# Factorization tower on one core: chunk 0 copied in pieces, a second rows buffer, tower weights loaded later, seven unread matmuls

**Trace summary.** The page is one execution under the profiler, slowest core; times in us unless marked ns, Lnnn a source line. Parts: engine busy times, 40 slices in busy tenths (PEclk is TensorE's granted clock), DMA queues, the critical chain, the costliest instruction groups (busy, mean ns, idle before and its releaser), DMA issues.

```text
span 671.1 us, 7079 instructions
## 1 busy us (share of the span) xinstructions
PE 627.0 (93%) x1848; PEld 348.5 (52%) x1848; DVE 461.0 (69%) x432; ACT 244.1 (36%) x298; POOL 493.3 (74%) x324
## 2 busy tenths in 40 slices
PE   0078999999999999999999999999999999999998
PEld 0025464656555564646555565646465555656346
DVE  2255786959595976869594968778595949686510
ACT  1121432515251524426152515334261525252231
POOL 6434897969788887879697888888796979557042
PEclk9988999999999999999999999999999999999998
DMA  7674553626364555536264646446262646450000
GB/s 256 174 222 140 191 163 121 193 79 194 121 209 142 195 156 179 168 87 210 83 207 125 209 142 195 156 167 180 91 201 75 202 142 210 139 188 0 0 1 0
DMA packets 76807, 99.18 MB, mean 148 GB/s; under 512 B 28117, under 2 KB 31317, under 8 KB 76544
## 3 DMA queue, kind: packets, MB, share of 16 engines
q1 hardware_dynamic: 69378, 93.30, 42.7%
q10 hardware_dynamic: 2302, 4.52, 2.0%
q0 software_dynamic: 5120, 1.29, 1.9%
HBM read 97.80 MB, written 5.47 MB: 154 GB/s over the span
## 4 chain that ended last, share of the span: by engine, by line
PE 88%; issue 6%; POOL 5%; POOLq 0%; ACT 0%; DVE 0%
PE acc L677 84%; POOL gathered_x L399 4%; PE top_acc L719 1%; POOL z_lo L408 1%; PE top_acc L696 1%; PE top_acc L699 1%; PE top_acc L695 1%; POOLq L394 0%; PE acc L724 0%; ACT x_tiles L588 0%; DVE y_sb L527 0%; PE x_same L695 0%; PE acc L695 0%; PE acc L696 0%; PE x_same L696 0%
## 5 line engine op out<-in xcount | busy, mean ns | idle before, releaser
L677 PE MATMUL acc<-z,w_raw 128*128 128x512 f32 (+1 forms) x928 | 423.9, 597 | 35.4 <-DVE z L472 35.4
L472 DVE TENSOR_TENSOR z<-x_tiles,h 128x1024 f32<-128x1024 f32 x320 | 369.5, 1218 | 122.1 <-ACT h L555 99.8
L408 POOL TENSOR_TENSOR z_lo<-z,z_hi 128x1024 fp32r<-128x1024 f32 x144 | 339.1, 2389 | 87.3 <-ACT z_hi L541 87.2
L677 PEld LDWEIGHTS acc<-z,w_raw 128*128 128x128 f32 (+1 forms) x928 | 177.4, 191 | 210.6 <-issue 191.8
L541 ACT ACTIVATE z_hi<-z 128x1024 fp32r<-128x1024 f32 x144 | 152.2, 1058 | 141.9 <-DVE z L472 138.9
L399 POOL DMA_INDIRECT gathered_x<-table_dram,rows_now x160 | 151.3, 946 | 69.1 <-issue 69.1
L677 PE MATMUL acc<-z_hi,w_lo 128*128 128x512 f32 x288 | 164.9, 572 | 5.1 <-POOL z_lo L408 5.1
L677 PE MATMUL acc<-z_lo,w_hi 128*128 128x512 f32 x288 | 115.3, 401 | 0.0
L555 ACT ACTIVATE h<-acc,bias 64x512 f32<-64x512 f32 x64 | 41.4, 647 | 196.2 <-PE acc L677 195.3
L472 DVE TENSOR_TENSOR z<-x_tiles,x_same 117x1024 f32<-117x1024 f32 x64 | 67.1, 1085 | 55.8 <-DMA x_tiles<-x_scratch 39.1
L677 PE MATMUL acc<-z_hi,w_hi 128*128 128x512 f32 x256 | 102.1, 399 | 0.0
(11 more groups left out here) (38 smaller groups left out, 44.9 us busy)
## 6 DMA issues: line engine op xcount, KB each, us to landing
x_tiles<-x_scratch SPq DMA_DIRECT2D x64, 512.0 KB, 5.1
x_tiles<-x_scratch SPq DMA_DIRECT2D x32, 1024.0 KB, 5.3
x_tiles<-x_scratch SPq DMA_DIRECT2D x16, 768.0 KB, 7.8
x_tiles<-x_scratch SPq DMA_DIRECT2D x32, 128.0 KB, 6.8
x_scratch<-x_scratch SPq DMA_DIRECT2D x16, 234.0 KB
x_same_in<-x_scratch SPq DMA_DIRECT2D x48, 78.0 KB
gathered_x<-table_dram,rows_now POOLq DMA_INDIRECT x160, 2.3
w_raw<-w_dram ACTq DMA_DIRECT2D x2, 1280.0 KB, 7.7
```

The lines of the kernel that those rows point to most:

```text
L408: nc.gpsimd.tensor_tensor(z_lo[0:k, q, 0:n, :], z[0:k, s, 0:n, :], z_hi[0:k, q, 0:n, :].bitcast(F32), ALU.subtract)\
L472: nc.vector.tensor_tensor(z[0:k, s, 0:n, :], in0, h.unsqueeze(1).broadcast_to([k, n, COLS]), ALU.mult).then_inc(z_ready, 1)
L677: final = nc.tensor.matmul(acc[layer][:, :], w, of, start=(first and t == j and u == 0), stop=(last and t == j + n - 1 and u == len(parts) ...
```

**Starting point.**

- median of 3 runs: 675.09 us (674.06 to 675.12)
- profiled execution, its own time: 672.91 us
- its span: 671.1 us
- busy: TensorE / GpSimd / VectorE / ScalarE: 93% / 74% / 69% / 36%
- TensorE busy in 0 to 30, 30 to 40, 40 to 50, 50 to 60, 60 to 70 us: 0, 7.23, 5.63, 10.00, 7.08 us
- TensorE busy in 70 to 110, 110 to 150, 150 to 190 us: 39.54, 40.00, 40.00 us
- granted clock in 30 to 40, 40 to 50, 50 to 60, 60 to 70 us: 1.00, 0.77, 0.89, 0.83
- TensorE's waits in all: for `z`, for `z_lo`, for the tower's activations: 35.4, 5.1, 1.3 us

**Reference program.**

```python
e = jnp.stack([tbl_0[ids[:, 0]], ..., tbl_38[ids[:, 38]]], axis=1)   # 512 x 39 x 16
# _L0_rec_ref(x=e, ...), F0 = 39, S = 128:
for i, S in enumerate(LAYER_SIZES):
    Fk = h.shape[1]
    Wr = Ws[i].reshape(F0, Fk, S)
    out = relu(einsum('bfd,bgd,fgs->bsd', x, h, Wr) + bs[i][None, :, None])
    if i != n_layers - 1:
        h, direct = (out[:, :S // 2], out[:, S // 2:])
    else:
        direct = out
    outs.append(direct)
z = sum(concatenate(outs, axis=1), axis=-1)
h = concatenate([z, dense_ctx], axis=1)
h = maximum(h @ W_top1 + b_top1, 0.0)
h = maximum(h @ W_top2 + b_top2, 0.0)
y = h @ W_top3
```

**Modification.** The ranges of gathers that are written together become four (4, 3, 2 and 1 gathers), each with a semaphore of its own. In chunk 0 ScalarE's queue copies each of them as soon as it is written, and ScalarE's queue loads the three blocks of `x_same_in`, while SyncE's queue loads the tiles; of chunk 0's tiles the last eight (of the 20) are loaded after chunk 1's rows are written. The buffer of gathered rows and the buffer of row numbers are doubled, so that chunk 1 is gathered without waiting for chunk 0's writes, and GpSimd's loop is unrolled by two. ScalarE places `x_same` of chunk 0 ahead of its splits of the weights, and VectorE makes layer 0's products ahead of its own. The seven loads of the tower's weights go out after ScalarE's work on chunk 0. TensorE runs five matmuls that nobody reads ahead of chunk 0's layer 0, and two behind it.

```diff
--- before.py
+++ after.py
@@ -58,7 +58,7 @@
 
 
 
-GATHERED = [(0, 5), (5, GATHERS - 1), (GATHERS - 1, GATHERS)]
+GATHERED = [(0, 4), (4, 7), (7, GATHERS - 1), (GATHERS - 1, GATHERS)]
 
 
 def gathered_in(g):
@@ -68,6 +68,8 @@
 
 GATHERS_AT = {14: GATHERS}
 RING = 8
+
+WARM_BEFORE, WARM_BETWEEN = 5, 2
 SPLIT_RING = 5
 
 
@@ -185,15 +187,14 @@
         return ctx.enter_context(nc.semaphore(name))
 
     with ctx:
-        WRITES = 16 * len(GATHERED)
         COPIES = 16 * 2
 
         x_scratch = nc.dram_tensor("x_scratch", [CHUNKS, X_ROWS, COLS], F32, kind="Internal")
 
-        ids_sb = sb("ids_sb", [128, CHUNKS * GATHERS], I32)
+        ids_sb = sb("ids_sb", [128, (CHUNKS + 1) * GATHERS], I32)
         bases_sb = sb("bases_sb", [128, GATHERS], I32)
-        rows_now = sb("rows_now", [128, GATHERS], I32)
-        gathered_x = sb("gathered_x", [128, GATHERS, DIM])
+        rows_now = sb("rows_now", [128, 2, GATHERS], I32)
+        gathered_x = sb("gathered_x", [128, 2, GATHERS, DIM])
 
 
         w_raw = {0: sb("w0_raw", [PAIR_ROWS, TILES0, SIZE]), 1: sb("w1_raw", [128, TILES, SIZE]),
@@ -249,10 +250,11 @@
 
         ids_loaded = sem("ids_loaded")
         x_gathered = [sem(f"x_gathered{p}") for p in range(len(GATHERED))]
-        scratch_written = sem("scratch_written")
+        scratch_written = [sem(f"scratch_written{p}") for p in range(len(GATHERED))]
         x_same_loaded = sem("x_same_loaded")
         x_same_ready = sem("x_same_ready")
         scratch_copied = sem("scratch_copied")
+        first_copied = sem("first_copied")
         doubles_loaded = [sem(f"doubles_loaded{p}") for p in range(len(PARTS0))]
         last_loaded = sem("last_loaded")
         singles_loaded = [sem(f"singles_loaded{p}") for p in range(len(PIECE_AT))]
@@ -292,6 +294,22 @@
 
             return i * SPLITS + splits(earlier(g, run) + [GROUPS[g]])
 
+        def repeated(n, f0, f1):
+
+            first, more = x_scratch[n, f0:f0 + 1, :], x_scratch[n, FIELDS + f0:FIELDS + f0 + 1, :]
+            src = bass.AP(first.tensor, first.offset, [[COLS, f1 - f0], [0, ROWS_COPIED], [1, COLS]])
+            dst = bass.AP(more.tensor, more.offset,
+                          [[COLS, f1 - f0], [FIELDS * COLS, ROWS_COPIED], [1, COLS]])
+            return dst, src
+
+        def rest(n):
+            whole = FIELDS * (1 + ROWS_COPIED)
+            return x_scratch[n, whole:X_ROWS, :], x_scratch[n, 0:X_ROWS - whole, :]
+
+        def same_block(n, k):
+            row = SAME_AT[k]
+            return x_same_in[FIELDS * k:FIELDS * (k + 1), :], x_scratch[n, row:row + FIELDS, :]
+
         block = ctx.enter_context(nc.Block())
 
         @block.sync
@@ -303,23 +321,18 @@
                     if g1 < GATHERS:
                         x_c = x_scratch[c.n, PER * g0:PER * g1, :].rearrange(
                             "(g f) (r d) -> (f r) g d", f=PER, d=DIM)
-                        sp.dma_start(x_c, gathered_x[:, g0:g1, :]).then_inc(scratch_written, 16)
+                        sp.dma_start(x_c, gathered_x[:, c.parity, g0:g1, :]).then_inc(scratch_written[p], 16)
                     else:
                         x_c = x_scratch[c.n, PER * g0:FIELDS, :].rearrange("f (r d) -> (f r) d", d=DIM)
-                        sp.dma_start(x_c, gathered_x[0:LAST, g0, :]).then_inc(scratch_written, 16)
+                        sp.dma_start(x_c, gathered_x[0:LAST, c.parity, g0, :]).then_inc(scratch_written[p], 16)
 
             def copy_scratch(c):
 
-                sp.wait_ge(scratch_written, c.n * WRITES + WRITES)
-                first, more = x_scratch[c.n, 0:1, :], x_scratch[c.n, FIELDS:FIELDS + 1, :]
-                src = bass.AP(first.tensor, first.offset, [[COLS, FIELDS], [0, ROWS_COPIED], [1, COLS]])
-                dst = bass.AP(more.tensor, more.offset,
-                              [[COLS, FIELDS], [FIELDS * COLS, ROWS_COPIED], [1, COLS]])
-                sp.dma_start(dst, src).then_inc(scratch_copied, 16)
-                whole = FIELDS * (1 + ROWS_COPIED)
-                sp.dma_start(x_scratch[c.n, whole:X_ROWS, :], x_scratch[c.n, 0:X_ROWS - whole, :])\
-                    .then_inc(scratch_copied, 16)
-                sp.wait_ge(scratch_copied, c.n * COPIES + COPIES)
+                for p in range(len(GATHERED)):
+                    sp.wait_ge(scratch_written[p], c.n * 16 + 16)
+                sp.dma_start(*repeated(c.n, 0, FIELDS)).then_inc(scratch_copied, 16)
+                sp.dma_start(*rest(c.n)).then_inc(scratch_copied, 16)
+                sp.wait_ge(scratch_copied, c.n * COPIES)
 
             def load_tiles(c, at, shift, n, done):
                 first = x_scratch[c.n, shift:shift + 1, :]
@@ -327,10 +340,8 @@
                 sp.dma_start(x_tiles[:, at:at + n, :], src).then_inc(done, 16)
 
             def load_same(c):
-                for k, row in enumerate(SAME_AT):
-                    rows = slice(FIELDS * k, FIELDS * (k + 1))
-                    sp.dma_start(x_same_in[rows, :], x_scratch[c.n, row:row + FIELDS, :])\
-                        .then_inc(x_same_loaded, 16)
+                for k in range(SHIFTS):
+                    sp.dma_start(*same_block(c.n, k)).then_inc(x_same_loaded, 16)
 
             def load_doubles(c):
                 at = BUFFER[c.parity]
@@ -345,16 +356,17 @@
                     if PIECE_AT[p] <= at < (PIECE_AT + [TILES])[p + 1]:
                         load_tiles(c, at, shift, n, singles_loaded[p])
 
-            sp.dma_start(ids_sb[:, :], ids).then_inc(ids_loaded, 16)
+            sp.dma_start(ids_sb[:, 0:CHUNKS * GATHERS], ids).then_inc(ids_loaded, 16)
             sp.dma_start(bases_sb[:, :], bases).then_inc(ids_loaded, 16)
             c0, c1 = Chunk(0), Chunk(1)
             write_scratch(c0)
-            copy_scratch(c0)
-            load_same(c0)
+
+            sp.wait_ge(first_copied, 16 * (len(GATHERED) + 1))
             load_doubles(c0)
-            for p in range(len(PIECE_AT)):
+            load_singles(c0, 0)
+            write_scratch(c1)
+            for p in range(1, len(PIECE_AT)):
                 load_singles(c0, p)
-            write_scratch(c1)
             copy_scratch(c1)
             load_doubles(c1)
 
@@ -387,18 +399,22 @@
         @block.gpsimd
         def _(pool):
             def find_rows(c):
-
-                nc.gpsimd.tensor_tensor(rows_now[:, :], ids_sb[:, bass.ds(c * GATHERS, GATHERS)],
+                if not (isinstance(c.n, int) and c.n < 2):
+
+                    for p in range(len(GATHERED)):
+                        pool.wait_ge(scratch_written[p], c.n * 16 - 16)
+                nc.gpsimd.tensor_tensor(rows_now[:, c.parity, :], ids_sb[:, bass.ds(c.n * GATHERS, GATHERS)],
                                         bases_sb[:, :], ALU.add)
 
                 pool.drain()
 
-            def gather(g):
+            def gather(c, g):
 
                 n = 128 if g < GATHERS - 1 else LAST
                 nc.gpsimd.indirect_dma_start(
-                    gathered_x[0:n, g, :], None, table,
-                    bass.IndirectOffsetOnAxis(ap=rows_now[0:n, g:g + 1], axis=0)).then_inc(x_gathered[gathered_in(g)], 16)
+                    gathered_x[0:n, c.parity, g, :], None, table,
+                    bass.IndirectOffsetOnAxis(ap=rows_now[0:n, c.parity, g:g + 1], axis=0))\
+                    .then_inc(x_gathered[gathered_in(g)], 16)
 
             def low(i, g, run=None):
                 layer, _, n, _ = GROUPS[g]
@@ -412,28 +428,28 @@
             mine = [g for g in range(len(GROUPS)) if GROUPS[g][3] == "G"]
 
             pool.wait_ge(ids_loaded, 32)
-            find_rows(0)
-            for g in range(GATHERS):
-                gather(g)
-
-            pool.wait_ge(scratch_written, WRITES)
-            find_rows(1)
-            for g in range(GATHERS):
-                gather(g)
-            with pool.Fori(0, CHUNKS - 2) as i:
-
+            for c in (Chunk(0), Chunk(1)):
+                find_rows(c)
+                for g in range(GATHERS):
+                    gather(c, g)
+
+            def iteration(c):
                 done = 0
                 for g in range(len(GROUPS)):
                     if g in GATHERS_AT:
                         if not done:
-
-                            pool.wait_ge(scratch_written, i * WRITES + 2 * WRITES)
-                            find_rows(i + 2)
+                            find_rows(c.after(2))
                         for n in range(done, done + GATHERS_AT[g]):
-                            gather(n)
+                            gather(c.after(2), n)
                         done += GATHERS_AT[g]
                     if g in mine:
-                        low(i, g)
+                        low(c.n, g)
+
+            mine = [g for g in range(len(GROUPS)) if GROUPS[g][3] == "G"]
+
+            with pool.Fori(0, CHUNKS - 2, 2) as i:
+                iteration(Chunk(i, 0))
+                iteration(Chunk(i + 1, 1))
             for g in mine:
                 low(CHUNKS - 2, g)
             for g in mine:
@@ -503,6 +519,8 @@
```

(37 more changed lines are left out.)

**Forecast.** The prediction took TensorE as full from about 79 us on; chunk 1's chain, about 5 us from gathers and some 3 us from write order, gave about 8.3 us: 675.1 - 8.3 = 666.8 us, range 664.3 to 669.8.

**Outcome.** Run time went down by 0.77%.

The changed kernel took 670.28 us (median; the kernel before took 675.11 in the same comparison). The ratio is 0.9923, 95% interval 0.9906 to 0.9939. One of its six runs, at 1,708.76 us, stands apart and is in no ratio (without it the median is 670.23). The forecast was 666.8 us with a range of 664.3 to 669.8, so the gain was overestimated: 8.3 us were expected and 4.8 came.

What follows compares the result with a forecast made beforehand.

Steps and rivals of the forecast that it cites:

- What bounds the kernel: TensorE is full from about 79 us on, so the change can only give what lies before that.
- Which arrival sets the end: Chunk 1's repeated block, arriving at 58.88 us before, still comes last, but less late; about 8.3 us in all.
- writing chunk 1 ahead of eight of chunk 0's tiles: In chunk 1's chain, this order takes off some 3 us more.
- The matmul behind chunk 2's gathers: Start of TensorE's long run, near 71.0 us in place of 79.31.
- The second buffer: Chunk 1's gathers waited 5.42 us for the single buffer, so they start about 5 us earlier.
- chunk 0's first tile load: Started at 26.75 us; put 2.4 us earlier with pieces copied as they come and the block on the other queue.
- The unread matmuls: Before chunk 0's layer 0: take the slow clock's part, end about 1 us after the first product; clock gain mostly absorbed.
- the first matmul of chunk 0's layer 1: Chunk 0's first real matmul, at 44.60 us before, comes about 4.2 us earlier.
- The tower's weights: Their moved loads hold ScalarE for some 5 us in chunk 1, where buffered products should cover it.

**Why the forecast had the right sign and too large a gain.**

**What bounds the kernel.** The forecast said that TensorE is full from about 79 us on, and that only what lies before it can move. The forecast gain was 8.3 us (675.1 to 666.8) and the measured one 4.8 (675.11 to 670.28). The bound was right: in windows of 200 to 400 and 400 to 620 us TensorE was busy 200.00 and 220.00 us in both kernels.

**Which arrival sets the end.** The forecast said that chunk 1's repeated block (`x_same_in`, three times 39 rows) comes last: ScalarE places it before it makes the next high part, GpSimd needs that for the low part, and TensorE waits. That was right, and it is the main cause of the measured outcome. The block reached `x_same` at 54.30 us in place of 58.88, 4.6 us earlier, TensorE left its wait at 58.37 in place of 62.95, also 4.6 us, and the median fell by 4.8 us (interval 4.1 to 6.3). That this wait sets the end is shown by a run of the changed kernel with one more edit, the block's three loads ahead of chunk 1's tiles: block in use at 48.12, the 4.41 us wait gone, 663.69 us, 6.6 us less.

**The step that failed.** The forecast summed 8.3 us for the block: about 5 from gathers that start earlier and about 3 from writing chunk 1 ahead of eight of chunk 0's tiles. At the issue of chunk 1's copies the sum was right: 38.07 against 46.28 us, 8.2 us. Its two terms were not, so the agreement is in part luck: with chunk 1's gathers made to wait again the copies went out 1.9 us later, with the tiles put back ahead of the writes 4.0 us later. The forecast then carried the 8.2 us forward as if the transfers behind kept their lengths. The tile loads that had been moved behind the writes were now directly ahead of the copies, and the copies took 6.6 us in place of 3.5; the block itself took 7.0 us to arrive in place of 6.4. That is 3.6 us, and 8.2 - 3.6 is the 4.6 that were measured. The matmul behind chunk 2's gathers that started at 79.31 before, and that the forecast put at 71.0, started at 75.00. With the tiles put back ahead of the writes the copies took 3.7 us, but started 4.0 us later, and the kernel took 672.01 us: the order is worth 1.7 us, not 3. In all runs the copies took 6.6 to 6.7 us where these tile loads were issued just ahead of them, and 3.5 to 3.7 where they were not. The 0.6 us of the block itself are within its spread from execution to execution in this order (6.4 to 8.7 us).

The Trainium skill, page "DMA: Bandwidth & Descriptors", section "Queues, rings and completion order", says that each of the 16 engines consumes the descriptors of one queue in ring order. The runs agree with it: the same block took 2.9 us when issued ahead of the tiles and 7.0 us behind them. Whether the order within the queue or the load on the 16 engines makes the difference is not shown, as no run put the block on another queue; nor did one let ScalarE make the high part ahead of placing the block.

**The second buffer.** The forecast gave it some 5 us at the gathers, and the first gather did start 4.7 us earlier (19.01 against 23.73). But in the kernel before, this buffer alone moved nothing (675.41 us, ratio 1.0005): SyncE issued the writes behind all of chunk 0's tile loads, and the copies went out at 46.39 against 46.28. Earlier data is worth something only where the queue is free to take it. In the changed kernel SyncE's queue is free earlier, because chunk 0's first tile load is issued at 22.16 and not 26.75 (the forecast allowed 2.4 us of these 4.6). With chunk 1's gathers made to wait again the changed kernel took 671.07 us, its copies went out only 1.9 us later, and the measurement does not tell its time from 670.28. How the gain is shared between copying chunk 0 in pieces and the buffer stays open.

**The unread matmuls.** The forecast said that the clock they keep up is mostly absorbed in the wait. That was right in kind: layer 0 ran in 6.28 us and not 9.16 (7.86 in the changed kernel without these matmuls), the first matmul of chunk 0's layer 1 came 4.7 us earlier (39.91; forecast 4.2), and TensorE stood 4.41 us where it had stood 2.92. Without them the kernel took 671.12 us, 0.8 more by the median, with overlapping intervals; TensorE then reached the wait 2 us later. The forecast had the first five end about 1 us after the first product; they ended 2.11 us before layer 0 began, and layer 0 still ran at full clock.

**The clock after the wait.** The forecast did not count this one. Windows of the kernel before (us, PE busy, PEld, DVE, ACT, POOL, granted clock, DMA share, GB/s):

```profile
62.00:64.00 2.00, 1.05 (x3) 0.86 (x4) 1.66 (x2) 0.00 (x0) 1.06 (x2) 0.63 0.00 0
64.00:66.00 2.00, 2.00 (x6) 1.61 (x5) 0.00 (x0) 0.00 (x0) 1.01 (x2) 0.52 0.00 0
66.00:68.00 2.00, 2.00 (x6) 0.81 (x5) 0.00 (x0) 0.00 (x0) 1.69 (x2) 1.00 0.07 8
```

The changed kernel, from 58 us on:

```profile
58.00:60.00 2.00, 1.64 (x4) 1.35 (x5) 1.07 (x2) 0.00 (x0) 0.47 (x2) 0.50 0.00 0
60.00:62.00 2.00, 2.00 (x6) 1.20 (x5) 0.00 (x0) 0.00 (x0) 1.60 (x2) 0.50 0.07 4
62.00:64.00 2.00, 2.00 (x4) 0.95 (x3) 0.00 (x0) 0.00 (x0) 1.39 (x3) 0.51 0.04 4
64.00:66.00 2.00, 2.00 (x6) 0.80 (x5) 0.00 (x0) 0.00 (x0) 1.70 (x2) 1.00 0.06 8
```

Before, TensorE came back from a 2.92 us wait at 62.95 and was at half clock (1.2 GHz) until about 66, 3 us. After a 4.41 us wait it came back at 58.37 and stayed at half clock until about 64, 5.6 us, so it lost about (5.6 - 3) / 2 = 1.3 us more. The weight loads bear this out: the first one of chunk 1's layer 0 was issued at 68.81 before and at 65.53 in the changed kernel, so the lead had shrunk from 4.6 to 3.3 us. Part of it came back where the kernel before waited once more, at 79.31. By 642 us, where the tower's first part is done, the changed kernel is 4.0 us ahead in the profiles (646.13 against 642.12). The last 1.0 us of the pair goes at the very end, where the tower's second layer took 2.61 us in the profiled execution of the kernel before and 3.62 in that of the changed one: the granted clock was 0.92 in 665 to 667 us of the first and 0.58 in 661 to 663 us of the second.

With the block's loads ahead of the tiles the clock was 1.00 in every window from 48 to 80 us, but not before:

```profile
44.00:46.00 2.00, 1.25 (x3) 1.06 (x4) 2.00 (x3) 0.80 (x2) 2.00 (x2) 0.62 0.22 82
46.00:48.00 2.00, 2.00 (x5) 1.43 (x5) 2.00 (x3) 0.79 (x1) 2.00 (x2) 0.53 0.59 149
```

In the changed kernel both of these windows are at 1.00, behind a wait of the same length (2.67 and 2.68 us). So that run reached the place of the 4.41 us wait 1.6 us later (its matmuls ahead of it end at 55.55 and not at 53.96), did not wait, and kept full clock where the changed kernel had 5.6 us at half clock. By this reading it gained 4.41 - 1.6 + 2.8 = 5.6 us; its profile is 6.0 us shorter (663.98 against 669.94) and its median 6.6. The clock behind the wait is thus the likely reason why that edit gained more than the 4.41 us of the wait.

The Trainium skill, page "TensorE: Matmul & The Clock Gate", section "What's actually happening", says that the gate has two states, half rate and full, and that the length of the slow part differs between runs. The windows agree with the two levels, 0.50 and 1.00; what lies between is a window in which the level changed. Both lengths are of one profile each, so the 1.3 us is a reading and was not isolated by a run.

**The tower's weights.** The forecast said that ScalarE's pause for their loads in chunk 1 costs nothing. TensorE's waits of the changed kernel show none behind 58.37 before the tower, so the trace bears it out; no run tried the loads in their old place.

**What to carry to other kernels.**

When a change moves one transfer forward, follow the queue to the last consumer and ask what now stands directly ahead of every later transfer: an advance at the issue is not an advance at the landing. Here 8.2 us at the copies' issue became 4.6 us at the block, and a small transfer that another engine blocks on (234 KB, three loads) belonged ahead of the bulk behind which it was issued, which was worth more (6.6 us) than the whole change (4.8 us). A buffer or a warm clock that feeds a wait earlier is paid out only as far as that wait moves.

**What the runs showed of the hardware.**

The time from a small load's issue to its use depended on what was ahead of it on the same queue: 2.9 us for the block (234 KB) alone, 6.4 to 7.2 us behind eight tiles' loads in four profiles, and 8.1 and 8.7 us in two others with the same loads ahead (47.61 to 55.75, and 49.32 to 58.02). Copies within HBM of 234 and 22 KB took 3.5 to 3.7 us with no tile load directly ahead and 6.6 to 6.7 us behind loads of eight tiles, 2 MB.

The granted clock behind waits of nearly the same length differed between executions: behind one of 2.68 us it stayed at 1.00, behind one of 2.67 us it was 0.62 and then 0.53.
